# Feed-forward weights by pieces, low parts on VectorE, and an earlier free output buffer in an attention and feed-forward kernel

**Trace summary.** One profiled execution on the slowest core, in us unless ns is written; L12 is line 12 of the kernel. 1 busy time (PEld: TensorE's weight loads), 2 busy tenths in 40 slices (PEclk: granted clock), 3 DMA queues, 4 the chain that ended last, 5 costly groups with the idle time before them and its releaser, 6 DMA issues.

```text
span 1622.6 us, 26347 instructions
## 1 busy us (share of the span) xinstructions
PE 1564.0 (96%) x9888; PEld 1032.4 (64%) x9888; DVE 1084.7 (67%) x2166; ACT 877.1 (54%) x1154; POOL 395.8 (24%) x261
## 2 busy tenths in 40 slices
PE   6999999999999999999999869999999999999997
PEld 5775454554544545445454358888888887888886
DVE  6779897898998989989899263444444344444443
ACT  3436666667677676776667734433434543443332
POOL 2112687865908030020313050000000000000000
PEclk9999999999999999999999989999999999999999
DMA  5425408144171330704510131222111463222221
GB/s 171 115 81 95 90 28 138 41 80 74 40 100 41 54 48 2 99 3 60 120 53 28 53 96 60 78 78 78 67 62 65 168 186 151 78 78 78 78 78 40
DMA packets 65505, 126.94 MB, mean 78 GB/s; under 512 B 8224, under 2 KB 49056, under 8 KB 59184
## 3 DMA queue, kind: packets, MB, share of 16 engines
q1 hardware_dynamic: 58352, 99.68, 25.0%
q0 software_dynamic: 7056, 25.96, 5.3%
HBM read 69.24 MB, written 30.75 MB: 62 GB/s over the span
## 4 chain that ended last, share of the span: by engine, by line
issue 45%; PE 42%; POOL 2%; DMA 2%; SPq 2%; DVE 2%; POOLq 0%; ACT 0%; ACTq 0%
PE ring L292 15%; PE att_ps_o L896 14%; PE att_ps_s L872 8%; PE att_ps_s L875 1%; DVE part_max L312 1%; PE ring L295 1%; DMA wide<-att 1%; POOL fin_h1l L1178 1%; SPq L88 1%; PE ring L882 1%; DMA raw<-in_h 1%; PE qkv_ps_kq L626 1%; POOL wide L1075 1%; PE qkv_ps_v L638 1%; PE ring L304 0%
## 5 line engine op out<-in xcount | busy, mean ns | idle before, releaser
L312 DVE TENSOR_REDUCE part_max<-ring 128x1 f32<-128x512 f32 (+3 forms) x1280 | 696.0, 603 | 85.2 <-PE ring L295 60.8
L821 ACT ACTIVATE att_probs<-att_ps_s 128x1024 f32<-128x1024 f32 (+3 forms) x640 | 544.5, 895 | 253.8 <-PE att_ps_s L875 125.9
L292 PE MATMUL ring<-wide 56*128 56x512 f32 (+3 forms) x640 | 217.1, 448 | 6.5 <-DMA wide<-att 3.9
L292 PE MATMUL ring<-att_ks,att_qs 56*128 56x512 f32 (+3 forms) x640 | 221.3, 444 | 2.1 <-issue 1.7
L1017 PE MATMUL fin_ps<-fin_hh,h1h 128*128 128x512 f32 x512 | 201.5, 394 | 10.7 <-ACT fin_ho L1225 10.7
L1017 PE MATMUL fin_ps<-fin_hl,h1h 128*128 128x512 f32 x512 | 200.4, 391 | 0.0
L1017 PE MATMUL fout_ps<-ah,wide 128*128 128x512 f32 x512 | 199.3, 389 | 0.1
L1017 PE MATMUL fout_ps<-al,wide 128*128 128x512 f32 x512 | 198.4, 388 | 0.0
L292 PEld LDWEIGHTS ring<-att_ks,att_qs 56*128 56x128 f32 x640 | 93.2, 183 | 147.7 <-DVE part_max L312 127.0
L292 PEld LDWEIGHTS ring<-wide 56*128 56x128 f32 x640 | 92.5, 185 | 145.4 <-DVE part_max L312 101.1
L872 PE MATMUL att_ps_s<-att_qs,att_ks 58*128 58x512 f32 (+3 forms) x640 | 159.8, 407 | 3.5 <-ACT att_probs L821 2.5
(11 more groups left out here) (145 smaller groups left out, 2372.9 us busy)
## 6 DMA issues: line engine op xcount, KB each, us to landing
h<-fin_ho SPq DMA_DIRECT2D x16, 1024.0 KB, 3.9
att<-h SPq DMA_DIRECT2D x8, 2048.0 KB, 9.3
raw<-in_h POOLq DMA_DIRECT2D x16, 512.0 KB, 4.7
raw<-in_h2w SPq DMA_DIRECT2D x16, 512.0 KB, 3.9
raw<-in_w POOLq DMA_DIRECT2D x10, 512.0 KB, 4.1
xs<-in_x SPq DMA_DIRECT2D x9, 512.0 KB, 4.6
vs<-qkv_vt POOLq DMA_DIRECT2D x8, 544.0 KB, 4.2
att_ks<-xo_xn SPq DMA_DIRECT2D x32, 128.0 KB
```

Of the source, the lines that this page charges most:

```text
L292: last = nc.tensor.matmul(bank[:, 0:w], env["qs"][n % 2][p][rows, t * P:(t + 1) * P], env["ks"][n % 2][p][rows, c * TB:c * TB + w], start= ...
L312: nc.vector.reduce_max(part_max[:, h, t, c:c + 1], env["ring"][at % RING][:, 0:max_width(t, c)], axis=AX.X).then_inc(env["ring_used"], 1)
L821: nc.scalar.activation(probs[k % P_SLOTS][:, 2 * p:2 * p + 2, skip:TB], ps_s[p][:, :, skip:TB], ACT.Exp).then_inc(exp_done, 1)
```

**Timings so far.**

| what | value |
| --- | --- |
| median of 3 runs (lowest, highest) | 1621.39 us (1618.68, 1623.14) |
| profiled execution: its own time, its span | 1624.36 us, 1622.6 us |
| busy share: TensorE, VectorE, ScalarE, GpSimd | 96%, 67%, 54%, 24% |
| TensorE busy, 955 to 965 us and 965 to 975 us | 3.29 us and 5.98 us of 10 |
| granted TensorE clock: 945 to 955, 955 to 965, 965 to 975, 975 to 1000 us | 1.00, 0.87, 0.61, 1.00 |
| TensorE busy, 1235 to 1245, 1245 to 1260, 1260 to 1300 us (end of the first half, start of the second) | 10.00, 15.00, 40.00 us: all of it |
| layer one, block 0: starts of the gates (ScalarE) | 936.72, 938.58, 940.42, 942.25, 944.66, 948.13, 951.00 us |
| GpSimd's low parts of h1 | 8, from 935.7 to 974.2 us, 2.37 us each (median) |
| loads of `h1` pieces to landing (median): issued by SyncE, by GpSimd | 3.9 us, 4.7 us |
| TensorE waiting for `fout_bl` in the second half | 7.6 us in 9 waits, longest 2.3 us |
| last matmul ends, last add of the output ends | 1613.4 us, 1620.0 us |

**Reference program.**

```python
def layernorm(x): return (x - mean(x)) / sqrt(var(x) + 1e-5)

x = x + layernorm(attention(layernorm(x), W_kqv, m))      # x: 2 x 2048 x 256, 16 heads, causal, f32
u = layernorm(x)
h = silu((u @ w1.T) * s1) * ((u @ w2.T) * s2)             # 256 -> 1024
h = gelu((h @ h1.T) * t1)                                 # 1024 -> 1024, layer two
h = gelu((h @ h2.T) * t2)                                 # 1024 -> 1024, layer three
x = x + layernorm((h @ w3.T) * s3)                        # 1024 -> 256
# w1, w2, h1, h2, w3 hold -1, 0 or 1
```

**Patch.** The weights lie in DRAM as pieces of 128 x 1024 numbers, so that a load takes 4 KB in a row for each partition (before: runs of 512 bytes for `h1` and `h2`). `h2_free` is raised at the start of the stage. GpSimd issues the `h1` loads, and VectorE makes the eight low parts, after it has prepared block 1 and before it splits it. The two pieces of `w3` are loaded as pieces 3 and 6 instead of 1 and 3, VectorE makes each of the weights' low parts behind an activation's low part, and TensorE waits only for w3's high parts. The last block is scaled, normalised, added and stored tile by tile. Waits for stores of `x1` and `h2` move to the second half.

```diff
 def stage_ffn_in(nc, env):
         def sp_program(sp):
+            sp.sem_inc(h2_free, 1)
             sp.wait_ge(x1_done, 1)
             sp.dma_start(x1[0], xo[:, :, :]).then_inc(x1_out, 16)
             sp.dma_start(xs[:, :, :], x_blocks[1]).then_inc(x_in, 16)
-            sp.wait_ge(env["w_split"], WEIGHT_STEPS)
-            for o in range(HC):
-                if o >= 2:
-                    sp.wait_ge(w_lo_done, o - 1)
-                sp.dma_start(staged(stage, o, HC), second_piece(env["h1"], h1h, o)[0]).then_inc(lo_in[o % 2], 16)
-            sp.sem_inc(h2_free, 1)
...
         def pool_program(pool):
-            def second_layer_lo(first, last):
-                for o in range(first, last):
-                    cols = slice(o * P, (o + 1) * P)
-                    pool.wait_ge(lo_in[o % 2], 16 * (o // 2 + 1))
-                    nc.gpsimd.tensor_tensor(h1l[:, :, cols], staged(stage, o, HC), h1h[:, :, cols].bitcast(F32), ALU.subtract).then_inc(w_lo_done, 1)
-                    pool.wait_ge(w_lo_done, o + 1)
-
-            pool.wait_ge(env["ring_used"], LAST_RINGED + 1)
-            second_layer_lo(0, HALFC)
+            def load_raw(o):
+                pool.dma_start(staging(stage, o), env["h1"][o]).then_inc(lo_in[o % 2], 16)
+
+            for o in range(2):
+                load_raw(o)
             deviations(2, 4)
-            second_layer_lo(HALFC, HC)
+            for o in range(2, HC):
+                pool.wait_ge(w_lo_done, o - 1)
+                load_raw(o)
             deviations(4, 2 * BLOCKS)
...
-            with dve.Fori(0, LAST) as g:
+            def second_layer_lo(o):
+                cols = slice(o * P, (o + 1) * P)
+                dve.wait_ge(lo_in[o % 2], 16 * (o // 2 + 1))
+                nc.vector.tensor_tensor(h1l[:, :, cols], staged(stage, o, HC), h1h[:, :, cols].bitcast(F32), ALU.subtract).then_inc(w_lo_done, 1)
+
+            layer1(0)
+            prepare(nc, dve, env, 1)
+            for o in range(HC):
+                second_layer_lo(o)
+            x_parts(1)
+            with dve.Fori(1, LAST) as g:
...
 def stage_ffn_out(nc, env):
-        pieces = [late[0], last_layer[0], late[1], last_layer[1]] + late[2:]
-        W3_AT = (1, 3)
+        pieces = late[:3] + last_layer[:1] + late[3:5] + last_layer[1:] + late[5:]
+        W3_AT, W3_STEPS = (3, 6), (2, 4)
...
             def body(g, last_block, first=False):
+                if first:
+                    weight_lo(0)
                 for o in range(HC):
-                    if first:
-                        weight_lo(piece_of(o))
-                        if o < DC:
-                            weight_lo(W3_AT[o])
                     dve.wait_ge(bh_done, HC * g + o + 1)
                     nc.vector.tensor_tensor(bl[:, o, :], hf[o % 2][:, :], bh[:, o, :].bitcast(F32), ALU.subtract).then_inc(bl_done, 1)
+                    if first and o + 1 < HC:
+                        for n in range(piece_of[o] + 1, piece_of[o + 1] + 1):
+                            weight_lo(n)
+                if last_block:
+                    finish()
+                    return
...
+            def finish():
+
+                def normalise(t):
+                    dve.wait_ge(rstd, 2 * LAST + 2 * t + 2)
+                    nc.vector.tensor_scalar(yo[:, t, :], y[:, t, :], mv[:, t, 0:1], rs[:, t:t + 1], ALU.subtract, ALU.mult).then_inc(n_done, 1)
+                    dve.wait_ge(n_done, LAST + t + 1)
+                    nc.vector.tensor_tensor(yo[:, t, :], yo[:, t, :], xr[:, t, :], ALU.add).then_inc(o_done, 1)
...
+                for t in range(NT):
+                    dve.wait_ge(y_ps, NT * LAST + t + 1)
+                    nc.vector.tensor_tensor(y[:, t, :], ps_y[t][:, 0:D], s3[:, :], ALU.mult).then_inc(y_done, 1)
+                    dve.wait_ge(y_done, NT * LAST + NT + t + 1)
+                    nc.vector.bn_stats(st[:, t, :], y[:, t, :]).then_inc(stats, 1)
+                    dve.wait_ge(stats, STATS * LAST + 2 * t + 1)
+                    nc.vector.bn_aggr(mv[:, t, :], st[:, t, :]).then_inc(stats, 1)
+                    if t:
+                        normalise(t - 1)
+                normalise(NT - 1)
...
         def pe_program(pe):
-                pe.wait_ge(w_lo_done, W3_AT[-1] + 1)
+                if exact:
+                    pe.wait_ge(w_hi_done, DC)
+                else:
+                    pe.wait_ge(w_lo_done, W3_AT[-1] + 1)
```

More of the change, by code:

```diff
@@ L941, in stage_attention, with weight_piece, staging @@
         return dict(sp=sp_program, pool=pool_program, act=act_program, dve=dve_program, pe=pe_program)
[L944 to L948, removed]
+def weight_piece(src, k, hi, lo):
+    chunks = hi.shape[1]
+    n = W_PIECE // chunks
+    cols = slice(k * n, (k + 1) * n)
+    return src[k], hi[:, :, cols], lo[:, :, cols] if lo is not None else None, chunks
+def staging(stage, n):
+    return stage[n % 2][:, :, :].rearrange("p t d -> p (t d)")
 def staged(stage, n, chunks):
-    return stage[n % 2][:, :, :].rearrange("p t d -> p (t d)").rearrange("p (c n) -> p c n", c=chunks)
+    return staging(stage, n).rearrange("p (c n) -> p c n", c=chunks)
 def check_pieces(env):
@@ L959, in check_pieces @@
     for name in ("w1", "w2", "h1", "h2w", "w3"):
-        flat = env[name].rearrange("(p a) n -> p (a n)", p=P)
-        out += [flat[:, o:o + W_PIECE] for o in range(0, flat.shape[1], W_PIECE)]
+        out += [env[name][k] for k in range(env[name].shape[0])]
     return out
@@ L1049, in fin_piece @@
     if n < LAYER1_PIECES:
-        k, o = n % 2, n // 2 * (W_PIECE // DC)
-        return weight_piece(env[("w1", "w2")[k]], env["w12"][k][0], env["w12"][k][1], o, W_PIECE // DC)
-    return second_piece(env["h1"], env["h1h"], n - LAYER1_PIECES)
+        k = n % 2
+        return weight_piece(env[("w1", "w2")[k]], n // 2, env["w12"][k][0], env["w12"][k][1])
+    return weight_piece(env["h1"], n - LAYER1_PIECES, env["h1h"], None)
 def round_weights(nc, pool, env, pieces, raw_in, done):
@@ L1059, in fetch @@
         n = pieces[k]
-        src, _, _, chunks = fin_piece(env, n)
-        pool.dma_start(staged(env["raw"], k, chunks), src).then_inc(raw_in[k % 2], 16)
+        pool.dma_start(staging(env["raw"], k), fin_piece(env, n)[0]).then_inc(raw_in[k % 2], 16)
     before = CHECKED_PIECES if pieces[0] else CHECKED_PIECES + HC
@@ L1079, in round_weights @@
             fetch(k + 2)
-def second_piece(src, hi, n):
-    return src.rearrange("(c p) n -> p c n", p=P)[:, :, n * P:(n + 1) * P], hi[:, :, n * P:(n + 1) * P], None, HC
 def stage_ffn_in(nc, env):
@@ L1141, in load_next @@
                         sp.wait_ge(h2_hi_done, o - 1)
-                    sp.dma_start(staged(stage, o, HC), second_piece(env["h2w"], h2h, o)[0]).then_inc(env["w2_in"][o % 2], 16)
+                    sp.dma_start(staging(stage, o), env["h2w"][o]).then_inc(env["w2_in"][o % 2], 16)
             def body(g, last):
@@ L1152, in body @@
                     sp.dma_start(h2[g, :, HALFC * k:HALFC * (k + 1), :], ho[:, :, :]).then_inc(h2_out, 16)
-                    sp.wait_ge(h2_out, 32 * g + 16 * (k + 1))
-                    sp.sem_inc(h2_free, 1)
+                    if not (last and k):
+                        sp.wait_ge(h2_out, 32 * g + 16 * (k + 1))
+                        sp.sem_inc(h2_free, 1)
             with sp.Fori(0, LAST - 1) as g:
@@ L1165, in sp_program @@
             body(LAST, True)
-            sp.wait_ge(x1_out, 16 * BLOCKS)
         def pool_program(pool):
@@ L1205, in prepare_next @@
                     act.wait_ge(l1_ps, HC * LAST + HC)
-                nc.scalar.activation(second_piece(env["h2w"], h2h, o)[1], staged(stage, o, HC), ACT.Copy).then_inc(h2_hi_done, 1)
+                nc.scalar.activation(h2h[:, :, o * P:(o + 1) * P], staged(stage, o, HC), ACT.Copy).then_inc(h2_hi_done, 1)
                 if HALFC // 2 <= o < HALFC // 2 + HALFC:
@@ L1343, in stage_ffn_out @@
         al_done = env["al_done"]
-        late = [weight_piece(env["h2w"], h2h, h2l, o * P, P) for o in range(HC)]
-        last_layer = [weight_piece(env["w3"], w3h, w3l, o * P, P) for o in range(DC)]
-        pieces = [late[0], last_layer[0], late[1], last_layer[1]] + late[2:]
-        W3_AT = (1, 3)
-        def piece_of(o):
-            return 2 * o if o < DC else o + DC
+        late = [weight_piece(env["h2w"], o, h2h, h2l) for o in range(HC)]
+        last_layer = [weight_piece(env["w3"], o, w3h, w3l) for o in range(DC)]
+        pieces = late[:3] + last_layer[:1] + late[3:5] + last_layer[1:] + late[5:]
+        W3_AT, W3_STEPS = (3, 6), (2, 4)
+        piece_of = [n for n in range(len(pieces)) if n not in W3_AT]
         LAST = BLOCKS - 1
@@ L1357, in sp_program @@
             sp.wait_ge(env["h2_hi_done"], HC)
-            for n, (src, _, _, chunks) in enumerate(pieces):
+            for n, piece in enumerate(pieces):
                 if n >= 2:
                     sp.wait_ge(w_lo_done, n - 1)
-                sp.dma_start(staged(stage, n, chunks), src).then_inc(w_in[n % 2], 16)
```

(52 more changed lines are left out.)

**Estimate beforehand.** TensorE's waits were taken as the bound, with TensorE full elsewhere in the second half. 10.7 + 2.1 + 2.8 + 1 + 3.3 - 1.5 = 18.4 us gained, taken as 17.4: 1604.0 us, range 1599 to 1611.

**Outcome.** The edit hardly moved the run time (-0.35%).

| what | before | changed |
| --- | --- | --- |
| median of 20 runs each (lowest, highest) | 1624.39 us (1618.68, 1635.86) | 1620.28 us (1612.65, 1629.47) |
| ratio to before, 95% interval | 1 | 0.9965 [0.995, 0.998] |
| profiled execution, span | 1622.6 us | 1617.3 us |

By the ratio the kernel is faster by 0.35%, 5.7 us of 1624, with an interval of 3.2 to 8.1 us; the two medians lie 4.1 us apart. 5.7 us is a third of the 17.4 us that were forecast.

What follows compares the result with a forecast made beforehand.

Steps and rivals of the forecast that it cites:

- the 16.5 us that were counted: Start of block 1: VectorE's eight subtractions, paced by six reloads in two buffers, were to last 16.5 us from near 961.
- the wait of 10.7 us: Start of block 0: TensorE stops for layer two's Gelu, held up by SyncE's late buffer release; freeing it gains 10.7 us.
- the slow stretch behind: Block 0, after TensorE's pause: next Gelu 5.7 us after the last pair, usually 3.6, clock 0.61; about 2.1 us gained.
- layer one of block 0 gains 2.8 us: Layer one's gates slipped 3.2 us as GpSimd's subtractions overlap VectorE work; 2.8 us counted as gain.
- the chain costs TensorE 1.5 us: Start of block 1: x's low parts ready at 979 us, TensorE wants them near 978; 1.5 us counted as lost.
- loads of 3.3 us: Reloads in VectorE's low-part chain: 3.3 us each, estimated from 3.9 and 4.7 us of the shorter packets before.
- The reordered weights of the second half, 1 us: Second half: the reordered weights may save 1 us of TensorE's one wait of 2.3 us.
- The last block by tiles, 3.3 us: Kernel end: single tiles replace four-tile statistics and halves; last add ends near 1616.7 instead of 1620.0, 3.3 us less.

**Why the prediction was wrong.**

The kernel gained 0.35%, 5.7 us; 17.4 us had been forecast, with a range that began at a gain of 10. The main cause: on VectorE the eight low parts of layer two's weights stood ahead of the low parts of block 1's x, and their chain, paced by six reloads of two staging buffers, lasted 22.5 us instead of the 16.5 us that were counted. TensorE waited 6.8 us for x's low parts and then ran its first eight matmuls in 3.6 us where 1.8 is usual (the granted clock was 0.77 from 985 to 1000 us). Layer one of block 1 took 26.55 us where 17.9 is usual: 8.6 us lost, where 1.5 had been counted. By the two profiled executions, whose spans differ by 5.3 us, that is 7.1 of the 12.1 us missing.

From ScalarE's load of the Gelu table for layer two of block 0 to that of block 1 it took 54.16 us, where a block without a stall takes 44.9: 9.3 us lost, 8.6 in layer one and 0.6 in layer two before it. With the six reloads left out alone the interval was 44.88 us and the kernel took 0.9937 of the time before; with the low parts left out too, 44.91 us and 0.9909. With the same work moved behind a later block's x the interval was 44.91 us and the kernel took 0.9919 of the time before. The whole change took 0.9965. The forecast of 1604 us stood on a median before of 1621.39 us from three runs; twenty gave 1624.39. So gains are compared here, not times.

- That freeing the output buffer first removes the wait of 10.7 us, and with it the slow stretch behind: right. Layer two of block 0, from its Gelu table load to the next Silu table load, went from 39.69 to 27.61 us, 12.1 less, against 12.8 forecast. The 0.6 us that it took above the 26.99 of the run without reloads hold a wait of 0.4 us for the Gelu behind the store of the first half of `ho`. With the buffer freed first and nothing else changed, layer two took 7.1 us less than before: the wait of 10.7 us went, but one of 3.3 us for the normalised tile came.
- That layer one of block 0 gains 2.8 us once GpSimd's subtractions are gone: right in mechanism. VectorE's low parts there no longer take 2.69 us, and layer one, from the Silu table load to the Gelu table load, took 19.83 us, 3.2 less than before, in the run without reloads, where the granted clock stayed at 1.00. With the buffer alone freed first and the subtractions left on GpSimd it took 23.17. In the changed kernel's profile it was 21.44, with a clock of 0.94 and 0.89 in two stretches of it, so 1.6 us were gained.
- That the chain costs TensorE 1.5 us: this is the step that failed. It took loads of 3.3 us, scaled down from 3.9 and 4.7 because the new packets are longer, and a start at 961 us. Measured: 3.8, 3.8, 4.3 and 4.4 us from issue to landing for the last four reloads, but 5.2 and 7.4 us for the first two. GpSimd issues 0.3 us after a low part ends. So from one low part to the next in the same buffer it took 5.3 to 5.9 us, where 4.5 was counted, and at first 6.7 and 8.9 us. The start came at 964.1 us, but layer two ended later by as much (981.3 us, where 978 was counted), so the start cost nothing; the length of the chain did. The Trainium skill's page DMA: Bandwidth & Descriptors (Anatomy of one DMA, the GpSimd path) fits a transfer as 2.0 us plus its bytes over 436,000 per us; by that, an estimate, 512 KB take 3.2 us. The trace's 3.8 us and more decide.
- The sum left the other transfers out of the chain, and with it that freeing the buffer puts a store right onto the first reloads: the first half of `ho` (1 MB) was stored from 966.1 us and the second from 982.2, and the DMA engines were 0.75 and 0.62 busy in two stretches of 10 us. The two stores took 6.2 us to land (median); without the reloads they took 4.1 us. With the low parts moved behind a later block's x no store ran beside the first two reloads, and these took 3.9 and 4.7 us instead of 5.2 and 7.4. The Trainium skill's page DMA: Bandwidth & Descriptors (Issuing engines are not separate DMA queues) says that transfers issued by any of the engines run on the same 16 DMA engines and interleave, and these numbers agree. Of the 6 us by which the chain was longer than counted, 2.7 come from the second reload's 7.4 us instead of 4.7; the rest comes from loads that took more than 3.3 us without a store too, and from the 0.3 us ahead of each.
- The clock: the wait was counted without the slow stretch behind it, although such a stretch had been read from the trace before at the old wait (2.1 us). The wait of 6.8 us was followed by eight matmuls in 3.6 us (988.1 to 991.7) where 1.8 is usual; after the old wait of 10.7 us the first eight took 3.6 us too.
- The reordered weights of the second half, 1 us: nothing. TensorE waited 9.0 us for the activations' low parts there, against 7.6 before, the longest 3.3 against 2.3.
- The last block by tiles, 3.3 us: the last add came 3.4 us earlier behind the last matmul (3.2 against 6.65 us), but from that add to the end it was 4.1 us instead of 2.6, so that 1.9 us were left. In the runs without reloads and without low parts, which have the same end, the last part was 3.6 and 3.4 us.

**What to carry to other kernels.**

Work moved to an engine that runs it in program order costs by where it stands and what it waits for: VectorE was idle for 12.8 of 22.5 us, nearly all of it while the inputs of x's low parts lay ready. Find which of that engine's results the bottleneck wants next, and put work that waits for transfers behind it. A chain through two staging buffers lasts as long as its loads and its handshakes, here 22.5 us for 9.8 us of work; size it by the landing times measured in a stretch with the same traffic, and ask which stores the change lets start at the same moment. And count a new wait with the slow stretch behind it.

**What the runs showed of the hardware.**

- GpSimd's 128 x 1024 subtractions slowed some VectorE operations far more than they were slowed themselves: four scalings that take 1.38 us took 5.49 and 5.55 us beside them, a low part of 0.68 us up to 2.69, while GpSimd's own went from 2.37 to at most 2.92 us. A product that reads TensorE's results where TensorE wrote them kept its 0.75 us beside such a subtraction (in the kernel before, at 945.18 us). The same subtraction takes 1.23 us on VectorE.
- Two 512 KB loads that GpSimd issued 1.1 us apart landed in 3.9 and 4.7 us where no store ran beside them, and in 5.2 and 7.4 us where a store of 1 MB was issued between them; that store took 6.8 us instead of 3.9. A load and a store of these sizes issued 1.1 us apart later in the changed kernel took 4.3 and 5.7 us.
- The time to the end of attention, with the same TensorE instructions, differed by 15 us between the profiled executions, more than any effect here. The first Silu table load came at 923.5 us (with the low parts moved later) where the granted clock from 100 to 300 us was 0.98 and 1.00, and at 939.0 us (without the reloads) where it was 0.90 and 0.93. Differences of a few microseconds have to be read from intervals between marks.
- Four stores of 128 KB left the end 3.4 to 4.1 us behind the last add, two of 256 KB 2.5 to 2.6 us. Why stays open.
